# Graph network kernel: the per-tile sort in three bfloat16 parts, two groups of 16 tiles a pass

**Profiler page.** The page is one execution under the profiler, slowest core; times in us unless marked ns, Lnnn a source line. Parts: engine busy times, 40 slices in busy tenths (PEclk is TensorE's granted clock), DMA queues, the critical chain, the costliest instruction groups (busy, mean ns, idle before and its releaser), DMA issues. The chain is left out here.

```text
span 7365.9 us, 101149 instructions
## 1 busy us (share of the span) xinstructions
PE 4944.2 (67%) x22059; PEld 3607.8 (49%) x22060; DVE 3928.0 (53%) x11577; ACT 2322.7 (32%) x6380; POOL 3601.4 (49%) x3676
## 2 busy tenths in 40 slices
PE   5477777777777777777777774666566666666653
PEld 4355555555555555555555553444444444444442
DVE  8555555555545555554545555555555555555555
ACT  0133233223323332332333222333333333333334
POOL 0344444444444444444444434565565556556554
PEclk9888888878888888888888876777777777777786
DMA  0333333333333333333333343333333333333332
GB/s 31 90 99 105 102 104 98 105 101 105 99 105 101 105 102 103 108 100 105 102 104 103 105 74 107 84 84 83 83 84 81 83 83 84 84 82 85 84 84 73
DMA packets 571245, 682.46 MB, mean 93 GB/s; under 512 B 367172, under 2 KB 402286, under 8 KB 570956
## 3 DMA queue, kind: packets, MB, share of 16 engines
q0 software_dynamic: 173520, 471.96, 24.1%
q1 hardware_dynamic: 382716, 196.39, 10.4%
q10 hardware_dynamic: 14976, 13.69, 0.5%
HBM read 653.36 MB, written 27.45 MB: 92 GB/s over the span
## 5 line engine op out<-in xcount | busy, mean ns | idle before, releaser
L584 POOL DMA_INDIRECT rows<-in_x,picked x1785 | 1796.2, 1006 | 1603.2 <-DVE picked L934 1087.6
L1373 POOL DMA_INDIRECT nbr<-nodetab,nbr_idx x1760 | 1666.1, 947 | 1158.5 <-issue 528.1
L926 DVE SCALAR_TENSOR_TENSOR unused<-bank,a_relu 128x258 bf16<-128x258 f32 x1632 | 670.3, 422 | 1615.6 <-remote 1200.5
L630 PE MATMUL bank<-rows,hot 128*128 128x320 f32 x3570 | 1401.0, 488 | 179.9 <-issue 176.9
L615 PE MATMUL bank<-w_edge,feats 128*128 128x258 f32 x3264 | 1146.6, 435 | 508.2 <-issue 271.6
L1403 PE MATMUL bank<-nbr,w 128*128 128x258 f32 x3520 | 1230.0, 509 | 233.7 <-ACT w L1449 171.0
L1435 ACT ACTIVATE w<-off,logit 128x128 f32<-128x128 bf16 x1760 | 562.0, 390 | 1668.0 <-DVE logit L1488 1365.9
L1403 PEld LDWEIGHTS bank<-nbr,w 128*128 128x128 f32 x3520 | 842.0, 251 | 500.7 <-ACT w L1449 250.0
L615 PEld LDWEIGHTS bank<-w_edge,feats 128*128 128x128 f32 x3264 | 596.3, 213 | 688.7 <-issue 359.7
L630 PEld LDWEIGHTS bank<-rows,hot 128*128 128x128 f32 x3570 | 655.3, 216 | 529.8 <-issue 352.1
L1394 PE MATMUL bank<-ident,w 128*128 128x128 f32 x1760 | 368.8, 345 | 752.0 <-ACT w L1435 488.9
(11 more groups left out here) (297 smaller groups left out, 5539.0 us busy)
## 6 DMA issues: line engine op xcount, KB each, us to landing
feats<-in_edge SPq DMA_DIRECT2D x408, 256.0 KB
rows<-in_edge SPq DMA_DIRECT2D x255, 128.0 KB, 2.6
rows<-in_x,picked POOLq DMA_INDIRECT x1785
nbr<-nodetab,nbr_idx POOLq DMA_INDIRECT x1760
rows<-in_edge SPq DMA_DIRECT2D x153, 160.0 KB, 2.8
nbr_idx<-nbr_all SPq DMA_DIRECT2D x440, 2.0 KB
nodetab<-tab ACTq DMA_DIRECT2D x52, 129.0 KB, 2.1
x_blk<-in_x SPq DMA_DIRECT2D x52, 128.0 KB
```

The costliest lines, as they stand in the source:

```text
L584: pool.indirect_dma_start(out=rows[:, s, 0:D], out_offset=None, in_=a["x"], in_offset=bass.IndirectOffsetOnAxis(ap=picked[h][:, s:s + 1].b ...
L630: ins = mm(S_PS, hot[j % HR][:, s - STARTS[j], :], rows[:, s, :], start=(s == 0), stop=(s == SA - 1), skip_group_check=True)
L926: v.scalar_tensor_tensor(unused[:, k % EB, :], banks[k % EB][:, 0:D + 2], 0.0, a_relu[:], ALU.max, ALU.mult, accum_out=r_cur[u][:, k:k + 1 ...
L1373: pool.indirect_dma_start(out=nbr[:, u * GC + k, :], out_offset=None, in_=nodetab, in_offset=bass.IndirectOffsetOnAxis(ap=nbr_idx[u][:, k: ...
```

**Old kernel.**

- median of 3 executions: 7354.4 us (7351.89 to 7374.95)
- the profiled execution, own time: 7367.75 us
- its span: 7365.9 us
- mean granted TensorE clock: 0.807
- PE busy (matmul): 4944.2 us, 67%
- DVE busy: 3928.0 us, 53%
- POOL busy: 3601.4 us, 49%
- ACT busy: 2322.7 us, 32%

**Task.**

```python
# layer 0
messages = jnp.concatenate([nodes[senders], edges], axis=-1) @ W_message
agg = jax.ops.segment_sum(messages, receivers, num_segments=total_nodes)
h = _layer_norm(jax.nn.relu(agg) + nodes, ln_aggr_scale, ln_aggr_bias)
nodes_new = _layer_norm(nodes + _relu_mlp_skip(h, ...), ln_out_scale, ln_out_bias)
x = _layernorm(x + nodes_new)
# layer 1: tgt = src, nbr = dst
h = lrelu(x @ w_W + w_b);  edge_h = lrelu(edge_attr_128 @ ew_W + ew_b)
e_ij = jnp.concatenate([h[tgt], h[nbr], edge_h], axis=-1) @ a_W + a_b
alpha = softmax of e_ij over the edges of each tgt
out = jax.ops.segment_sum(alpha * h[nbr], tgt, num_segments=N)
x = _layernorm(x + lrelu(out))
```

**Modification.** The sort handles both groups of a pass at once and in 16 bits. The key and the logit of each edge are each split into three bfloat16 parts that add up to the float32 value; tagged has 3 x 2 x 50 columns in bfloat16, and the matmul is turned round: slot is the stationary operand, tagged (300 columns) the moving one. Each group's result is copied to bfloat16 by ScalarE and turned by three accumulating matmuls with the identity, which also adds the parts. The slot one-hots, made by ScalarE before (Abs, then Relu), are one VectorE comparison of 32 x 128 elements. Finding, folding, masking and ranking work on both groups in single operations. Operands that were broadcast with stride zero along the last axis are now stored twice side by side and read in pairs. Bucket counts at the start use the same pairing. Both sorted groups of a pass have buffers of their own, and write, place and keep_rows move to other places of the pass; the sort and all that surrounds it runs one pass behind.

```diff
@@ tensor
-                        ins = mm(SORT, tagged[u][:, t, :, :].rearrange("p f b -> p (f b)"), slot[u][:, t, :], start=(t == 0),
+                        at = u * L + t
+                        ins = mm(SORT, slot[:, at, :], tagged[:, at, :, :, :].rearrange("p n f b -> p (n f b)"), start=(t == 0),
                                  stop=(t == L - 1), skip_group_check=True)
+                def turn_rows(w, u):
+                    pe.wait_ge(o["packed"], w * U + (u + 1))
+                    for n in range(3):
+                        ins = mm(TURNED, sorted_bf[:, n, :], ident_bf[:], start=(n == 0), stop=(n == 2), skip_group_check=True)
+                    ins.then_inc(o["turned"], 1)
...
-                        if 3 <= k < 11:
-                            sort(g, 1 - u, (2 * k - 6, 2 * k - 5))
+                        for u, first in enumerate((4, 12)):
+                            if first <= kk < first + 4:
+                                sort(p, u, tuple(range((kk - first) * 4, (kk - first) * 4 + 4)))
+                        if kk in (9, 17):
+                            turn_rows(p, (9, 17).index(kk))
@@ scalar
-                    for t in range(c * EB, (c + 1) * EB):
-                        ins = s.activation(slot[u][:, t, :], iota_one[:], ACT.Abs, bias=rank[u][:, t:t + 1], scale=-1.0)
-                    ins = s.activation(near, near, ACT.Relu, bias=1.0, scale=-1.0)
+                def pack(w, u):
+                    act.wait_ge(o["sorted"], w * U + (u + 1))
+                    s.copy(sorted_bf[:].rearrange("p n c -> p (n c)"), SORT).then_inc(o["packed"], 1)
+                def keep_rows(w, u):
+                    act.wait_ge(o["turned"], w * U + (u + 1))
+                    act.wait_ge(rows_out, w * (U * 16) + (u + 1) * 16)
+                    s.copy(out_rows[u][0:N2, :], TURNED).then_inc(o["rows_ready"], 1)
@@ vector
-                    v.tensor_tensor(mine[:], upto[:, :, 1:L + 1].rearrange("p b t -> p t b"), hb[u][:], ALU.mult
+                    v.tensor_tensor(upto[:, :, 1:L + 1], upto[:, :, 1:L + 1], hf[:, :, 1:L + 1], ALU.mult).then_inc(o["masked"], 1)
+                def fold_blocks(p, n):
+                    v.tensor_tensor(upto[:, lo:lo + many, 1:L + 1], upto[:, lo:lo + many, 1:L + 1], upto[:, hi:hi + many, 1:L + 1],
+                                    ALU.add).then_inc(o["masked"], 1)
+                def slots(p):
+                    wait_alone(dve, (o["ranked"], p * 2 + 2), (o["sorted"], p * U + U))
+                    v.tensor_tensor(in_pairs(slot[:]), pairs_over(one_up[:], TILES), over_pairs(rank_two[:], P), ALU.is_equal
+                                    ).then_inc(o["slot_ready"], 1)
+                def tag_keys(p, n):
+                    v.tensor_tensor(in_pairs(tagged[:, :, n, 0, :]), in_pairs(hb[:]), over_pairs(key_two[:, n, :, :], NBP), ALU.mult)
+                def tag_logits(w, n):
+                    ins = v.tensor_tensor(in_pairs(tagged[:, :, n, 1, :]), in_pairs(hb[:]), over_pairs(r_two[:, n, :, :], NBP), ALU.mult)
+                def place(w, u, e):
+                    dve.wait_ge(rows_out, w * (U * 16) + (u + 1) * 16)
+                    v.tensor_copy(at_now[u][:], at_all[:, bass.ds(e * U + u, 1)]).then_inc(o["at_ready"], 1)
+                def body(p, e, tile):
+                    at = e * TILES
+                    split_logits(p, at)
+                    for kk in range(TILES):
+                        edge(p, kk)
+                        if kk < 3:
+                            tag_logits(p, kk)
+                        if kk == 4:
+                            find(p, at)
+                        if 5 <= kk < 8:
+                            totals(p, kk - 5)
+                        if kk in (8, 9):
+                            place(p, kk - 8, e)
+                        if kk == 10:
+                            key_pairs(p, at)
+                        if kk == 12:
+                            scan(p)
+                        if kk == 13:
+                            mask(p)
+                        if kk in (15, 16):
+                            fold_blocks(p, kk - 15)
+                        if kk == 17:
+                            rank_of(p)
+                        if kk == 18:
+                            rank_pairs(p)
+                        if kk == 19:
+                            slots(p)
+                        if kk in (20, 22, 24):
+                            tag_keys(p, kk // 2 - 10)
@@ vector, the bucket counts at the start
-                    v.tensor_tensor(here[g % 2][:], hi_f[:, g * L:(g + 1) * L].unsqueeze(2).to_broadcast([P, L, NB]),
-                                    iota_b[:].unsqueeze(1).to_broadcast([P, L, NB]), ALU.is_equal).then_inc(here_ready, 1)
+                    v.tensor_tensor(in_pairs(here[g % 2][:]), pairs_over(iota_b[:], L),
+                                    over_pairs(hi_two[:, g * L:(g + 1) * L, :], NBP), ALU.is_equal).then_inc(here_ready, 1)
```

More of the change, by code:

```diff
@@ L31 @@
 L = 16
+U = 2
+TILES = L * U
 EB = 4
@@ L47, in sizes @@
     blocks = -(-n_nodes // P)
-    passes = max(-(-used // (2 * L)), 2)
-    tiles = (passes + 2) * 2 * L
+    passes = max(-(-used // TILES), 2)
+    tiles = (passes + 2) * TILES
     chunks = -(-used // SA)
@@ L72, in build @@
     DST = 1 << (NB * P - 1).bit_length()
-    N2 = 2 * NB
+    NBP = NB + NB % 2
+    N2 = 2 * NBP
     assert N2 <= P
@@ L109, in wait_alone, with in_pairs, pairs_over, over_pairs @@
                 eng.wait_ge(on, count)
+        def in_pairs(t):
+            return t.rearrange("p t (c w) -> p t c w", w=2)
+        def pairs_over(row, many):
+            pairs = row.rearrange("p (c w) -> p c w", w=2)
+            return pairs.unsqueeze(1).to_broadcast([P, many, row.shape[1] // 2, 2])
+        def over_pairs(two, wide):
+            return two.unsqueeze(2).to_broadcast([P, two.shape[1], wide // 2, 2])
         iota = sb("iota", [P, P])
@@ L150, in build @@
             low_i = sb("low_i", [P, NT], I32, ctx)
-            here = [sb(f"here{b}", [P, L, NB], BF16, ctx) for b in range(2)]
+            here = [sb(f"here{b}", [P, L, NBP], BF16, ctx) for b in range(2)]
+            hi_two = sb("hi_two", [P, NT, 2], BF16, ctx)
             cnt_bc = sb("cnt_bc", [P, NS, NB], F32, ctx)
@@ L254, in _ @@
                     for t in range(L):
-                        ins = nc.tensor.matmul(bank[:, at:at + NB], ones_bf[:], here[g % 2][:, t, :], start=(t == 0), stop=(t == L - 1))
+                        ins = nc.tensor.matmul(bank[:, at:at + NB], ones_bf[:], here[g % 2][:, t, 0:NB], start=(t == 0), stop=(t == L - 1))
                     ins.then_inc(counted, 1)
@@ L334, in _ @@
                 link(v.tensor_copy(hi_f[:, 0:NT], hi_i[:]))
+                link(v.tensor_copy(hi_two[:], hi_f[:, 0:NT].unsqueeze(2).to_broadcast([P, NT, 2])))
+                link(v.tensor_copy(key[:, 0, :], low_i[:]))
                 link(v.tensor_scalar(dst_i[:], dst_i[:], NB * P - 1, None, ALU.min))
-                link(v.tensor_tensor(key[:], dst_i[:], low_i[:], ALU.add))
+                link(v.tensor_scalar(low_i[:], dst_i[:], P - 1, None, ALU.bitwise_and))
+                link(v.tensor_copy(key[:, 1, :], low_i[:]))
+                link(v.tensor_tensor(key[:, 2, :], dst_i[:], low_i[:], ALU.subtract))
                 dve.wait_ge(best_ready, 1)
@@ L455, in build @@
             a_relu = sb("a_relu", [P, D + 2], F32, ctx)
[L456 to L467, removed]
+            r_cur = sb("r_cur", [P, TILES], F32, ctx)
+            hf = sb("hf", [P, NB * U, L + 1], BF16, ctx)
+            keep = sb("keep", [P, NB * U, L + 1], BF16, ctx)
+            upto = sb("upto", [P, NB * U, L + 1], BF16, ctx)
+            iota_bt = sb("iota_bt", [P, NB, TILES], BF16, ctx)
+            fold = sb("fold", [P, NB * U, L // 2], BF16, ctx)
+            hb = sb("hb", [P, TILES, NBP], BF16, ctx)
+            rank = sb("rank", [P, TILES], BF16, ctx)
+            rank_two = sb("rank_two", [P, TILES, 2], BF16, ctx)
+            key_two = sb("key_two", [P, 3, TILES, 2], BF16, ctx)
+            r_two = sb("r_two", [P, 3, TILES, 2], BF16, ctx)
+            slot = sb("slot", [P, TILES, P], BF16, ctx)
+            tagged = sb("tagged", [P, TILES, 3, 2, NBP], BF16, ctx)
+            sorted_bf = sb("sorted_bf", [P, 3, N2], BF16, ctx)
+            r_rest = sb("r_rest", [P, TILES], F32, ctx)
+            out_rows = [sb(f"out_rows{u}", [P, P], F32, ctx) for u in range(U)]
+            at_now = [sb(f"at_now{u}", [P, 1], I32, ctx) for u in range(U)]
             x_blk = sb("x_blk", [P, D], F32, ctx)
@@ L571, in _, with write @@
                 p_ = nc.gpsimd
[L573 to L577, removed]
+                def write(p, u):
+                    wait_alone(pool, (o["rows_ready"], p * U + (u + 1)), (o["at_ready"], p * U + (u + 1)), (rows_out, p * (U * 16) + u * 16))
+                    pool.indirect_dma_start(out=recs, out_offset=bass.IndirectOffsetOnAxis(ap=at_now[u][0:N2, :].bitcast(U32), axis=0),
```

(147 more changed lines are left out.)

181 lines of the change are left out of this document (79 added, 102 removed).

**Forecast.** The prediction took each 81 us pass as TensorE's work plus a stall the change leaves alone. From 7354 us it took 153 for the loop and 30 before it, giving 7171; it predicted 7170, 8 in 10 between 6960 and 7370.

**Outcome.** Change in run time: +0.55%.

The changed kernel takes 7393.58 us (median of 10, 7385.86 to 7403.68) against 7353.15 us before: a ratio of 1.0055, 95% interval 1.0041 to 1.0068. It is slower by 0.55%. The profiled execution spans 7388.8 us.

A forecast was written before the change was run, and what follows sets the result against it.

The forecast's parts named there:

- TensorE's saving a pass, 3 us, times 51 passes: In the loop, cheaper sort less added turning and triangle matmuls saves TensorE 1 to 5 us a pass, likeliest 3: 153 us.
- a stall on data that the change does not touch: In each pass, TensorE idles while only GpSimd's gathers run; the change was to leave this stall as it was.
- ScalarE off the path: In the loop, ScalarE's slot one-hots, which go away, were held not to bound the time; no saving counted.
- the rival with 16-bit operations no faster: In the loop, VectorE takes 10 us more a pass and holds TensorE 3 us: 7480 us; slower overall was given 0.15.
- mostly hidden: In the loop, VectorE's sort work grows from 17 to 26 or 16 us, mostly hidden as VectorE is busy 42 of 81.
- The work before the loop: At the start, 106 bucket masks lose perhaps 0.4 us each, 40 us, less 10 for new setup: 30 us gained.
- The strongest way to the other side: 16-bit operations no faster; VectorE's tile 9 wait for a write holds TensorE 3 us a pass: 7480 us; slower overall 0.15.

**Why the prediction was wrong.**

The forecast was 7170 us with a range of 6960 to 7370; the kernel takes 7393.58 us, on the other side of no change.

The main cause of the slower time: the new turning matmuls (the three that turn a group's sorted result) stand at a place of TensorE's order where it has to wait, through ScalarE's copy, for a semaphore of its own that comes late while GpSimd gathers node rows. With only the turning of the first group moved from tile 9 to tile 11 of a pass, and ScalarE's copy of its result with it, the changed kernel took 0.9895 times the time of the kernel before instead of 1.0055; that 1.6%, some 120 us, is more than the whole loss. It is not the whole of the 183 us that were forecast and did not come: about 106 us of these are missing even then.

- **"TensorE's saving a pass, 3 us, times 51 passes" is the step that failed.** The busy time saved was at the upper end of the 1 to 5 us forecast: the sort fell from 13.8 to 6.0 us a pass (7 to 11 were forecast for the new one), and TensorE's busy time from 60.8 to 55.9. But a pass is not TensorE's work plus a fixed stall: TensorE's idle time rose from 20.1 to 25.9 us a pass, and with the turning moved it was still 22.3. Twice a pass GpSimd gathers node rows in a burst, for 21 and for 24 to 25 us; some ten microseconds into each burst the tiles' semaphores come late, the loop stops, and it goes on only after the burst. What counts is how much TensorE gets done before and inside such a stop. Before, it ran four tiles ahead there, up to tile 11. Changed, it halts at tile 9: 9.0 us of waiting a pass in front of the turning, and tiles 10 and 11 fall into the stretch after the burst, where TensorE is busy for 23.26 of 23.60 us. In the bursts its busy time fell from 34.0 to 29.9 us a pass, outside them it stayed at 26.7 and 26.2, and the burst stretches did not get shorter (50 and 51.6 us).
- **The stop was taken for a stall on data that the change does not touch.** That the gathers make it is shown: with every second gather left out the pass of the kernel before falls from 80.9 to 60.0 us. That the change does not touch it was wrong: with the turning two tiles later in TensorE's order, its busy time in the first burst stretch rose from 15.48 to 18.91 us and the pass fell by 2.5 us.
- **ScalarE off the path.** No run separates what its 686 us of saved busy time brought, but the new copy between sort and turning put ScalarE on TensorE's path: it starts 11.0 us after the recorded end of the last sort matmul (1965.4 to 1976.38 us).
- **VectorE.** The paired operations do run at the double rate (784 elements in 972 ns before, 1568 in 974 ns after), and its busy time rose only from 42.5 to 43.8 us a pass, so the rival with 16-bit operations no faster was wrong. Whether the rest is "mostly hidden" stays open. With half the gathers, where the stops are all but gone, both loops take the same time (3058 and 3060 us), and TensorE's waits in front of the logit matmuls grow from 75.6 to 104.8 us in 15 passes, but only 5 of these 29 us end with VectorE's reductions. With all gathers the same waits grow from 100.3 to 174.6 us in eleven passes, and there those that end with VectorE's reductions grow from 48.6 to 136.2 us; with the turning moved the waits are as long (175.7 us). VectorE's reductions in turn wait 252.7 us there for which the profile shows no releaser, as they do in the stops. The one run that moved VectorE's rank chain alone ran the two bursts together and took 1.0321 times the time before, so it does not tell either.
- **The work before the loop** gained 37 us, 30 were forecast.
- **The strongest way to the other side** named a wait for a write behind the second half's gathers, at tile 9, and 7480 us. A wait held by that burst, at tile 9, is what came, but by another path: TensorE waited at the turning for ScalarE's copy, not VectorE for the write, and the 16-bit operations did run faster. That the tile is the same is luck.

With the turning moved, about 77 us of the 183 forecast are there. Two runs bear on the rest: without 14 of the 32 sort matmuls of a pass the changed kernel's time falls by 4.3% (first group) or 3.4% (second). Taking off the 1.6% that the turning's wait explains leaves some 200 and 130 us, an estimate of 0.28 and 0.19 us a matmul: for the second group that is the 187 ns a tile that the rows show, for the first it is half as much again, so another wait went with it. The sort is cheaper than forecast; what it freed is taken back by waits, and which wait holds the rest is open.

One candidate that no run tests is the place of the second group's sort. Before, 4.78 us of the sort's 10.8 us a pass stood in the burst of 19 gathers and 0.60 us between the bursts; now 2.71 of 5.42 us stand between them, in the stretch where TensorE is busy nearly all the time. Moved back into that burst, it might give some of the missing gain; that is not shown.

Why semaphores of TensorE come late in a burst is not settled. The Trainium skill says on "Perfetto Trace Analysis" (section "Tensor Engine Instruction") that the recorded end of a matmul is an estimate and that the semaphore follows when the result is acknowledged. The trace agrees that the two differ here, by 11.0 us in a burst and 0.04 us outside, but cannot tell whether the matmuls ran late or only their semaphores. That matmuls also start singly late in a burst, up to 2.42 us of idle time before one that the profile puts down to no semaphore, speaks for instructions that come late as well; no run separates the two.

**What to carry to other kernels.**

Cut a loop at its bursts of transfers and count each engine's busy time by stretch before adding up a saving: time saved in a stretch whose length something else sets counts only by what an engine gets done beyond it. A new step between two engines (here matmul, copy, matmul) costs the wait in front of it, and in an engine that works in order it holds all that stands behind; place it where the engine would otherwise be held anyway. When a change moves the start of a burst, look at what the burst then collides with.

**What the runs showed of the hardware.**

- In a burst of 16 indirect gathers (one in 1.25 us; 115 to 135 GB/s in the burst stretches) a semaphore of TensorE released ScalarE 11.0 us after the recorded end of the matmul; outside the bursts the same wait ended 0.04 us after it. With bursts of 8 and 11 gathers instead of 16 and 19 the stops all but vanished and the pass of the kernel before fell by 20.9 us with the same matmuls.
- The stop did not come at a fixed time after a burst's start: VectorE's wait began some 13 us into the burst of 16 (1951.7 to 1964.7 us), and with the two bursts run together (35 gathers in 51 us) the longest, 17.55 us, began some 39 us after the start (1485.6 to 1524.6 us).
- With fewer stops the clock was higher: the mean granted clock in the loop (1000 to 1900 us) was 0.94 with half the gathers, against 0.82 before. In the fourth stretch of the changed kernel, after a stop, it was 0.50, the lower of the two levels, behind a stretch in which TensorE was busy for 14.44 of 26.90 us.
